# The weights of the next expert prepared on VectorE in eight pieces, with two buffers for the raw weights

## What was changed

Both parts of the next expert's weights are made by VectorE, in eight pieces of 128x512. In step k of an expert it makes that step's low part of hidden, then the cast of piece k and the subtraction of piece k - 1; the last subtraction follows the eighth step. GpSimd keeps the scatters alone. A second pair of raw buffers is added, and a load waits for the split of the expert two before instead of one before. The weights of the very first expert are still made by VectorE and GpSimd during attention.

```diff
-        w_loaded = signal("w_loaded", 2, 32)
-        w_high, w_split = signal("w_high", 2), signal("w_split", 2)
+        w_loaded = [signal(f"w_loaded{i}", 1, 32) for i in range(2)]
+        first_high, w_split = sem("first_high"), signal("w_split", 2)
...
+        w1_raws = [sb("w1_raw_even", [P, CH, HID], F32)[:, :, :], w1_raw]
+        w2_raws = [sb("w2_raw_even", [P, KH, C], F32)[:, :, :], w2_raw]
...
                 def next_weights(pair, i):
-                    sp.wait_ge(w_split.sem, w_split.at(pair, i - 1))
+                    sp.wait_ge(w_split.sem, w_split.at(pair, i - 2))
                     sp.sem_inc(idle, 1)
-                    load_weights(sp, pair, i)
+                    load_weights(sp, pair, i, w1_raws[i], w2_raws[i])
...
                 load_rows(0, 0)
-                with sp.Fori(0, NP - 1) as pair:
+                load_weights(sp, 1, 0, w1_raws[0], w2_raws[0])
+                with sp.Fori(0, NP - 2) as pair:
                     load_rows(pair, 1)
-                    next_weights(pair + 1, 0)
+                    next_weights(pair + 1, 1)
                     load_rows(pair + 1, 0)
-                    next_weights(pair + 1, 1)
+                    next_weights(pair + 2, 0)
+                load_rows(NP - 2, 1)
+                next_weights(NP - 1, 1)
+                load_rows(NP - 1, 0)
                 load_rows(NP - 1, 1)
...
+                def piece(w1_at, w2_at, k):
+                    if k < KH // 2:
+                        return w1_at[:, k // 2, k % 2 * CAP:(k % 2 + 1) * CAP]
+                    at = 2 * (k - KH // 2)
+                    return w2_at[:, at:at + 2, :]
+
+                def high_piece(i, k):
+                    dve.tensor_copy(piece(w1_part[i][0], w2_part[i][0], k),
+                                    piece(w1_raws[i], w2_raws[i], k)).then_inc(w_high.sem, 1)
+
+                def low_piece(pair, i, k):
+                    dve.wait_ge(w_high.sem, w_high.at(pair, KH * i + k))
+                    last = dve.tensor_tensor(piece(w1_part[i][1], w2_part[i][1], k), piece(w1_raws[i], w2_raws[i], k),
+                                             piece(w1_part[i][0], w2_part[i][0], k), ALU.subtract)
+                    if k == KH - 1:
+                        last.then_inc(w_split.sem, 1)
+
                 def run_expert(pair, i, next_pair):
                     for k in range(KH):
                         low_hidden(pair, i, k)
-                        if k == 1 and next_pair is not None:
-                            dve.wait_ge(g_full.sem, g_full.at(pair, NS * i - 1))
-                            high_weights(dve, next_pair, 1 - i, w1_part[1 - i], w2_part[1 - i])
+                        if next_pair is not None:
+                            if k == 0:
+                                dve.wait_ge(g_full.sem, g_full.at(pair, NS * i - 1))
+                                dve.wait_ge(w_loaded[1 - i].sem, w_loaded[1 - i].at(next_pair, 0))
+                            high_piece(1 - i, k)
+                            if k:
+                                low_piece(next_pair, 1 - i, k - 1)
                     if next_pair is not None:
+                        low_piece(next_pair, 1 - i, KH - 1)
                         rows_and_gates(next_pair, 1 - i)
                     give(pair, i)
...
-                def prepare(pair, i):
-                    low_weights_1(pool, pair, i, w1_part[i])
-                    low_weights_2(pool, w2_part[i])
-
-                def run_expert(pair, i, prepare_next):
-                    prepare_next()
+                def run_expert(pair, i):
                     for s in range(NS):
...
-                with pool.Fori(0, NP - 1) as pair:
-                    run_expert(pair, 0, lambda: prepare(pair, 1))
-                    run_expert(pair, 1, lambda: prepare(pair + 1, 0))
-                run_expert(NP - 1, 0, lambda: prepare(NP - 1, 1))
-                run_expert(NP - 1, 1, lambda: None)
+                with pool.Fori(0, NP) as pair:
+                    run_expert(pair, 0)
+                    run_expert(pair, 1)
```

More of the change, by code:

```diff
@@ L291, in max_of_tile, with load_weights @@
                                      top_score[g % 2][:, t, hd:hd + 1]).then_inc(s_done.sem, 1)
-        def load_weights(sp, pair, i):
+        def load_weights(sp, pair, i, w1_raw, w2_raw):
             sp.dma_start(w1_raw, w1.rearrange("e (c p) n -> e p c n", p=P)[pair * 2 + i]
-                         ).then_inc(w_loaded.sem, 16)
+                         ).then_inc(w_loaded[i].sem, 16)
             sp.dma_start(w2_raw, w2.rearrange("e (k p) n -> e p k n", p=P)[pair * 2 + i]
[L297 to L309, removed]
+                         ).then_inc(w_loaded[i].sem, 16)
         with ExitStack() as embedding:
@@ L803, in _ @@
             def _(sp):
-                for s in [m_loaded, *h_stored, w_loaded]:
+                for s in [m_loaded, *h_stored, *w_loaded]:
                     sp.sem_inc(s.sem, s.credit)
-                load_weights(sp, 0, 0)
+                load_weights(sp, 0, 0, w1_raw, w2_raw)
                 def body(steps):
@@ L832, in _ @@
                 sp.wait_ge(w_split.sem, w_split.at(0, 0))
-                load_weights(sp, 0, 1)
+                load_weights(sp, 0, 1, w1_raw, w2_raw)
                 for stored in h_stored:
@@ L999, in _ @@
             def _(dve):
-                for s in (w_high, denom_ready, y_ready, h_ready, moments_ready, logits_ready, vec, sel_ready,
+                for s in (denom_ready, y_ready, h_ready, moments_ready, logits_ready, vec, sel_ready,
                           gap_ready, ranks_out, slot_ready, stats_done):
@@ L1084, in body @@
                             dve.wait_ge(p_full.sem, p_full.at(NB - 1, 2 * NU - 1))
-                            high_weights(dve, 0, 0, w1_first, w2_first)
+                            dve.wait_ge(w_loaded[0].sem, w_loaded[0].at(0, 0))
+                            dve.tensor_copy(w1_first[0], w1_raw)
+                            dve.tensor_copy(w2_first[0], w2_raw).then_inc(first_high, 1)
                         elif what == "heads":
@@ L1155, in body @@
                             if n == 0:
-                                low_weights_1(pool, 0, 0, w1_first)
-                            else:
-                                low_weights_2(pool, w2_first)
+                                pool.wait_ge(first_high, 1)
+                                pool.tensor_tensor(w1_first[1], w1_raw, w1_first[0], ALU.subtract)
+                            else:
+                                pool.tensor_tensor(w2_first[1], w2_raw, w2_first[0],
+                                                   ALU.subtract).then_inc(w_split.sem, 1)
                         elif what == "stats":
@@ L1205, in tower @@
         number_ready = sem("number_ready")
+        w_high = signal("w_high", 2 * KH)
         b2_loaded = [signal(f"b2_loaded{i}", 1, 16) for i in range(2)]
@@ L1346, in _ @@
             def _(dve):
-                for s in (t_done, h_low, g_sum, g_ready, gate_half, gate_ready):
+                for s in (w_high, t_done, h_low, g_sum, g_ready, gate_half, gate_ready):
                     dve.sem_inc(s.sem, s.credit)
+                dve.sem_inc(w_high.sem, KH)
                 dve.memset(number[:, :], 0.0).then_inc(number_ready, 1)
```

## The computation

```python
buf = buf.at[eid, rank_c].set(tok, mode='drop')        # E = 8 experts, cap = 512
xg = xpad[buf]
h = jax.nn.gelu(jnp.einsum('ecd,edh->ech', xg, W1) + b1[:, None, :], approximate=False)   # d 256, h 1024
out = jnp.einsum('ech,ehd->ecd', h, W2) + b2[:, None, :]
weighted = out * w[..., None]
final = jnp.zeros((N + 1, C), xf.dtype).at[buf.reshape(-1)].add(weighted.reshape(-1, C))
```

## The kernel as it stood

| what | value |
| --- | --- |
| measured time | 718.06 us (median of 3) |
| profiled execution's own time | 718.27 us |
| its span | 716.5 us |
| busy in the span: PE, DVE, ACT, POOL | 580.3, 408.9, 316.7, 254.4 us |
| first product of the first expert | at 483.75 us |
| granted clock in 483-512, 512-541, 541-570, 570-599 us | 0.93, 1.00, 0.94, 0.94 |
| granted clock in 599-628, 628-657, 657-686 us | 1.00, 1.00, 1.00 |
| PE busy in each of these seven stretches of 29 us | 25.1 to 26.2 us |
| DVE busy in them | 15.9 to 19.6 us |
| POOL busy in them | 10.0 to 18.7 us |
| PE's eight transposes of the next expert's rows | from 676.83 us, next matmul 677.62 us |
| load of an expert's rows, issue to landing | 3.7 us |
| loads of the two raw matrices, issue to landing | 4.9 and 7.5 us |
| last scatter issued | 709.7 us |

### One profiled run, no edit

One profiled execution on the slowest core, in us unless ns is written; L12 is line 12 of the kernel. 1 busy time (PEld: TensorE's weight loads), 2 busy tenths in 40 slices (PEclk: granted clock), 3 DMA queues, 4 the chain that ended last, 5 costly groups with the idle time before them and its releaser, 6 DMA issues. The chain is left out here.

```text
span 716.5 us, 12917 instructions
## 1 busy us (share of the span) xinstructions
PE 580.3 (81%) x3869; PEld 394.2 (55%) x3869; DVE 408.9 (57%) x1042; ACT 316.7 (44%) x564; POOL 254.4 (36%) x214
## 2 busy tenths in 40 slices
PE   2899998488788887988888886319889889899892
PEld 2899996233234433443334423207778778778782
DVE  4645556667767666756676613204666666666632
ACT  2243442247656555654675363204434334334340
POOL 0354534200002050024202133523477384494533
PEclk9999999759989779985898589558999999999997
DMA  8766577501221113112310000420444445535122
GB/s 260 204 208 206 177 220 222 206 2 33 61 79 43 46 61 92 42 44 79 95 46 29 4 29 19 135 93 1 131 116 99 140 70 137 161 66 139 45 31 29
DMA packets 49137, 69.82 MB, mean 97 GB/s; under 512 B 7608, under 2 KB 32915, under 8 KB 49104
## 3 DMA queue, kind: packets, MB, share of 16 engines
q1 hardware_dynamic: 38064, 53.13, 24.6%
q0 software_dynamic: 6288, 7.77, 6.7%
q10 hardware_dynamic: 4752, 8.52, 3.3%
HBM read 46.10 MB, written 23.72 MB: 97 GB/s over the span
## 5 line engine op out<-in xcount | busy, mean ns | idle before, releaser
L289 DVE CUSTOM_DVE_ANT_0 masked<-bank,rel 128x512 bf16<-128x512 f32 x256 | 167.1, 688 | 77.1 <-PE bank L280 70.3
L970 ACT ACTIVATE probs<-bank 128x512 f32<-128x512 f32 x256 | 138.8, 594 | 104.2 <-PE bank L878 103.4
L1370 DVE TENSOR_TENSOR hidden<-act_raw,hidden 128x512 fp32r<-128x512 f32 x64 | 84.0, 1323 | 79.3 <-ACT hidden L1339 79.3
L280 PE MATMUL bank<-stacks 54*128 54x512 f32 x256 | 73.4, 570 | 38.0 <-DVE top_score L289 31.3
L1331 ACT ACTIVATE act_raw<-bank,b1T 128x512 f32<-128x512 f32 x64 | 43.8, 689 | 112.2 <-DVE hidden L1370 86.1
L1419 POOL DMA_INDIRECT out_dram<-given,taken x32 | 57.0, 1782 | 89.3 <-DVE given L1383 82.0
L280 PEld LDWEIGHTS bank<-stacks 54*128 54x128 f32 x256 | 27.2, 208 | 108.6 <-DVE top_score L289 78.7
L891 PE MATMUL bank<-probs,v_aug 128*32 128x512 f32 x512 | 81.1, 712 | 0.1
L878 PE MATMUL bank<-stacks 56*128 56x512 f32 x256 | 70.6, 543 | 0.0
L1152 POOL TENSOR_TENSOR m_rows<-m_raw,m_rows 4x512 fp32r<-4x512 f32 x16 | 20.2, 1264 | 140.4 <-ACT m_raw L961 140.4
L1180 POOL DMA_INDIRECT slots<-rows,slot_at x32 | 31.8, 994 | 59.7 <-DVE slot_at L1061 51.1
(11 more groups left out here) (164 smaller groups left out, 1240.6 us busy)
## 6 DMA issues: line engine op xcount, KB each, us to landing
stacks<-parts SPq DMA_DIRECT2D x192, 64.0 KB, 2.1
x_tiles_in<-in_x_dram SPq DMA_DIRECT2D x16, 512.0 KB, 4.9
parts<-qk_part ACTq DMA_DIRECT2D x32, 256.0 KB, 2.4
x_tiles_in<-in_L_ffn_W_dram SPq DMA_DIRECT2D x8, 1024.0 KB, 5.0
h_and_ln<-in_L_ffn_W_dram SPq DMA_DIRECT2D x8, 1024.0 KB, 7.5
slots<-empty SPq DMA_DIRECT2D x8, 520.0 KB, 6.0
taken<-slots SPq DMA_DIRECT2D x8, 520.0 KB, 3.7
out_dram<-h SPq DMA_DIRECT2D x8, 256.0 KB, 2.2
```

The lines of the kernel that those rows point to most:

```text
L280: pe.matmul(psS[(k + side) % 3][:, :], q_stack[deep, g, pair, t * P:(t + 1) * P], k_stack[deep, g, pair, :], start=True, stop=True).then_i ...
L289: dve.tensor_tensor_reduce(masked[k % 3][:, :], psS[k % 3][:, :], rel[:, first:first + T], 1.0, LOWEST, ALU.add, ALU.max, top_score[g % 2] ...
L970: act.activation(probs[n // GH % 2][:, hd, n % 2, :], psP[(2 * k + i) % 3][:, :], ACT.Exp, scale=slope[g * GH + hd]).then_inc(p_done.sem, 1)
L1370: dve.tensor_tensor(hidden[1][:, k, :], act_raw[k % 2][:, :], hidden[0][:, k, :], ALU.subtract).then_inc(h_low.sem, 1)
```

## Expected

The prediction took the ring of VectorE and ScalarE, lengthened by GpSimd's weight subtractions, to bound the experts' stage, and TensorE after the change. 718.1 - 29.6 + 2.0 = 690.5 us, range 686 to 698 us.

## Measured

New time over old: 0.9613, so faster.

The changed kernel took 687.71 us (median of 4 runs, 687.42 to 691.21) against 718.29 us for the kernel before (median of 4): 30.6 us less. The estimated ratio is 0.9613, 95% interval 0.9568 to 0.9657; it is not the quotient of the two medians, which is 0.9574 and lies in that interval.

What follows compares the result with a forecast made beforehand.

Steps and rivals of the forecast that it cites:

- two of its terms: Experts' stage: 29.6 us gone over seven experts with TensorE as the bound, and 2 us added for clock dips.
- two holds per expert: Experts' stage: VectorE's low-part subtraction takes 3.59 us instead of 0.69 us twice per expert, while GpSimd's 4.98 us subtraction runs.
- the ring of VectorE and ScalarE: Experts' stage: VectorE's low part of hidden and ScalarE wait on each other in turn; said to end last before the change.
- the pieces fit into VectorE's wait: Experts' stage: cast and subtraction add about 1.0 us per step, against 1.33 us in which VectorE waits for ScalarE.
- TensorE is then the bound: Experts' stage after the change: 22.8 us from the last expert plus 0.8 us transposing next rows, 23.6 instead of 27.8 us.
- 29.6: Experts' stage: forecast gain in us over seven experts, each taking 23.6 us instead of 27.8 us.
- each dip of the clock: Experts' stage: TensorE as the bound loses time whenever the granted clock falls; 2 us added to the forecast time.
- the allowance: The 2 us added to the forecast time for dips of the granted clock with TensorE as the bound.
- the rows of the next expert's tokens may come late: Experts' stage: rows loaded after the scatter need some 17 of 20 us, may cost a little; reason for the upper end.

## Afterwards

### Why the prediction was right, and where it was off

The prediction was 690.5 us, in a range from 686 to 698 us; 687.71 us were measured, against 718.29 us before. The mechanism, GpSimd holding VectorE, was right; that the total came within 3 us is partly luck, as two of its terms were off in opposite directions.

The main cause: GpSimd's subtractions of the next weights (128x2048 elements, about 5.0 us each) held VectorE's subtraction that makes the low part of hidden, so that it took 3.59 us instead of 0.69 us twice in every expert, and TensorE ran out of work. With the GpSimd subtractions of the kernel before all but left out, and the casts and the one raw buffer as they were, the kernel took 685.26 us against 714.13 us before on the same chip, a ratio of 0.9572; the changed kernel's is 0.9613 and their intervals overlap. The Trainium skill has this as a rule ("SBUF — State Buffer", section "Who interferes with whom"): a VectorE instruction with two inputs in SBUF contends with a GpSimd instruction that reads SBUF, and whoever issued first blocks the other for its whole instruction. The traces agree: GpSimd's instruction ended at 555.53 us and VectorE's at 556.08 us, 0.55 us later, so most of its own 0.69 us came behind GpSimd's.

Point by point:

- Forecast: two holds per expert put about 5.8 us on the ring of VectorE and ScalarE, some of it absorbed. Right. Of the 5.8 us about 2.8 us reached TensorE as waits (19.9 us in seven experts).
- Forecast: the pieces fit into VectorE's wait, so the ring does not grow. Right. Cast and subtraction took 0.42 and 0.68 us where 0.3 and 0.6 to 0.7 us were forecast, and about 0.4 us of the wait or more were left in the first seven steps; ahead of the eighth low part none was left, and TensorE did not wait for it. The cutting matters: with the same work on VectorE in one lump of 6.8 us after the second step the kernel took 718.53 us against 714.13 us before on the same chip, a ratio of 1.0064.
- Forecast: TensorE is then the bound, 23.6 us per expert. Right for most, short for those that begin a turn of the loop over pairs of experts. Timelines of the changed kernel: TensorE's first matmul of the third, fourth and fifth expert, with its wait in the third, and ScalarE's load of its table in the third:

```profile
529.38 0.49 PE L179 MATMUL bank<-takenT,stacks 128*128 128x512 f32 x1
...
533.25 0.50 PE L179 MATMUL bank<-takenT,stacks 128*128 128x512 f32 x1 [0.81 <-ACT act_raw L1330]
...
554.01 0.47 PE L179 MATMUL bank<-takenT,w_part 128*128 128x512 f32 x1
...
577.60 0.49 PE L179 MATMUL bank<-takenT,stacks 128*128 128x512 f32 x1
```

```profile
531.22 1.28 ACT L1330 ACT_TABLE_LOAD   x1 [3.87 <-PE bank L181]
```

  From 529.38 to 554.01 are 24.63 us, from there to 577.60 are 23.59 us. The third and the fifth expert, which begin a turn of the loop, take 24.63 us each; ScalarE loads its table once more there (1.28 us) ahead of the gelu, and TensorE waits 0.81 us for that gelu. The first expert begins a turn too; it takes 25.9 us, but the stage is counted only from its first low part. The others take 23.6 us. The eighth expert, from which the 23.6 us were read, lies outside the loop. The mean of the seven is 23.93 us, and they gained 27.35 us, not 29.6: this term was 2.3 us too large.
- Forecast: TensorE as the bound pays for each dip of the clock, 2 us to add. Wrong, and of the wrong sign. The dips before began within 1.3 us of the end of a wait of TensorE of 1.91 us; 6.7 us passed at the lower level, half of it lost by estimate, 3.4 us. They went away with the waits: in both profiles of the changed kernel the clock was 1.00 through the seven experts. The faster stage got a better clock, not a worse one. The two errors nearly cancel, by luck: 27.6 us were forecast with the allowance, 27.35 us measured in the stage.
- The rest, 690.5 to 687.7 us, lies ahead of the experts, in embedding and attention, which the change leaves all but as they were. Eight profiles, of the two kernels and their variants, reach the first expert's first low part anywhere from 482.4 to 490.1 us with practically the same instructions. The profile read for the prediction was at 489.96 us with a mean granted clock of 0.85 up to there, the one after at 486.09 us with 0.88; that the clock is the whole cause is inferred. When both kernels were run once more, on one chip, the medians were 715.24 and 687.17 us, 28.1 us apart, close to the 27.35 us of the stage.
- Forecast: the rows of the next expert's tokens may come late. They did not: TensorE never waited for them in the stage. Nor did the second raw buffer matter: alone in the kernel before it gave 1.000, and without it the changed kernel took 686.56 us against 687.17 us with it on the same chip.

### What to carry to other kernels

If an instruction is longer at some places than elsewhere for the same shape, look at what another engine runs just then: here 3.59 against 0.69 us pointed to the cause before anything was changed. An engine with free time inside a ring can take much more work, but only in pieces smaller than its wait; the same 6.8 us in one place, after the second step, gave the whole gain back. When a bound moves to TensorE, read the clock of the stretch in which it never waits, and take the cycle from inside the loop, not from the peeled end.

### What the runs showed of the hardware that was not expected

- With the casts on VectorE and the weights' subtractions on GpSimd in pieces of 128x512, the kernel took 698.91 us. Two such GpSimd subtractions back to back held VectorE through both (3.08 us, ending 0.56 us after the second), while between two of 128x2048 in the kernel before VectorE got in at the boundary: its 3.59 us ended 0.55 us after the first, with the second recorded as running from 555.50 to 560.51 us. Why the two differ stays open. In four of the six holds by a pair, VectorE's record even begins 0.04 to 0.44 us before GpSimd's, so the recorded starts do not show which of the two was first.
- In the kernel before, every one of the seven experts had a wait of TensorE of 1.9 us, and the clock fell to the lower level behind two of them. With the weights' preparation in one lump on VectorE it fell behind four of seven waits of 2.7 to 3.2 us; those waits cost 20.7 us directly and about 8.4 us more through the clock. With GpSimd's pieces of 128x512, where the longest wait was 1.0 us, it stayed at 1.00.
- GpSimd's instruction for a scatter, 1.54 us alone, stretched to 2.76 us where VectorE cast 2048 elements in one instruction; with casts of 512 elements the longest was 1.81 us.
